# Graph attention with the scores computed turned: keys stationary and unprojected, queries moving, row maxima spread over the partitions by a product with ones

### What is the reference?

```python
# x: (2048, 256) f32; adj: (2048, 2048) f32 of zeros and ones; W_stack: (2, 256, 512)
def _gat_layer(x, W, adj):
    proj = x @ W
    Wh, Ws = jnp.split(proj, 2, axis=-1)
    scores = Wh @ Ws.T
    a = jax.nn.softmax(scores, axis=-1) * adj
    out = a @ Wh
    out = out + x
    return jax.nn.leaky_relu(out, 0.01)
...
x = _layernorm(x + _L0_gnn_ref(x, adj, L0_gnn_W_stack), axis=-1)      # two layers of it
x = _layernorm(x + _L1_gnn_ref(x, adj, L1_gnn_W), axis=-1)            # normalised (A+I) @ x @ W, relu
x = _layernorm(x + _L2_gnn_ref(x, adj, ...), axis=-1)                 # (adj/deg) @ x @ Wn' + x @ Ws' + b, relu
x = _layernorm(x + _L3_gnn_ref(x, adj, ...), axis=-1)                 # adj @ (relu(adj @ (x @ W1) + b1) @ W2) + b2
```

### What does the change do?

The quick path is rewritten as a program of its own (`quick_program`); the path for an adjacency that is not exact in bf16 is a second program after it. With M = Wq Ws', scores = x M x', so the keys are the rows of x transposed, without a projection. M is computed once per layer, from weights that TensorE turns. The queries x M are projected transposed, in groups of 512 rows, and the values directly from x, in matmuls of 256 columns.

Attention goes by groups G of 512 queries and units of two key tiles (2 x 128 keys by 512 queries, 1024 columns a partition, 32 units a layer). Keys are stationary, queries move: the scores come out turned, keys on the partitions. ScalarE copies each unit from PSUM to SBUF (`keep_scores`), VectorE keeps a running maximum over the units in SBUF, the four 128x128 pieces of it are turned, reduced, put on a diagonal and spread over the partitions by a product with a matrix of ones (`broadcast`). VectorE subtracts (`shift`), ScalarE does exp, VectorE or GpSimd adds to a running sum, GpSimd multiplies with the turned mask (bf16, loaded with a transposing DMA), ScalarE and VectorE split, and TensorE multiplies (`attend`): per key tile and query tile three matmuls of 256 columns. The turns of the probabilities are gone. The scores of unit s + 10 are computed ahead of the sums of unit s. The four running outputs leave PSUM by one copy a group. The adjacency's bf16 halves are cast by ScalarE, which also sums the degree; the count of inexact low halves reads the adjacency a second time. The first sums of block 1 are placed between the last units, and the widening of the first four turned adjacency tiles moves to ScalarE. The helper `exact3` (three matmuls for each pair) is unchanged.

```diff
+WIDE = ("V0_0", "G0_0", "S0", "S1", "S2", "S3", "S4", "S5", "G0_1", "S6", "S7", "V0_1", "S8", "V0_2", "S9", "G0_2",
+        "S10", "S11", "V0_3", "S12", "S13", "G0_3", *(f"S{u}" for u in range(14, 32)),
+        "G1_0", "S32", "S33", "S34", "S35", "V1_0", "S36", "S37", "G1_1",
+        "V1_1", "G1_2", "S38", "S39", "V1_2", "V1_3", "G1_3", *(f"S{u}" for u in range(40, 64)))
+WIDE_SPLIT = tuple(name for name in WIDE if name[0] != "S")
+
...
+    def sum_on_gpsimd(u):
+        l, _, p = unit(u)
+        return p in ((1, 3, 5) if l == 0 else (1, 2, 3, 5, 6))
...
+    def gpsimd(pool):
+        def add_up(u):
+            if not sum_on_gpsimd(u):
+                return
+            pool.wait_ge(s_exp, u + 1)
+            ge(pool, s_sumv, units_summed(u - 1, False))
+            ge(pool, s_sump, units_summed(u - 1, True))
+            nc.gpsimd.tensor_tensor(rtot[:, :, :], rtot[:, :, :], prob[u % 2][:, :, :], ALU.add).then_inc(s_sump, 1)
+
+        def mask_unit(u):
+            n = u // 2
+            pool.wait_ge(s_piece[n % 3], 16 * (n // 3 + 1))
+            pool.wait_ge(s_exp, u + 1)
+            if sum_on_gpsimd(u):
+                pool.wait_ge(s_sump, units_summed(u, True))
+            else:
+                pool.wait_ge(s_sumv, units_summed(u, False))
+            tiles = slice(2 * (u % 2), 2 * (u % 2) + 2)
+            nc.gpsimd.tensor_tensor(prob[u % 2][:, :, :], prob[u % 2][:, :, :], mask[n % 3][:, tiles, :],
+                                    ALU.mult).then_inc(s_msk, 1)
...
+    def scalar(act):
+        def keep_scores(u):
+            act.wait_ge(s_wide, nth(WIDE, f"S{u}"))
+            ge(act, s_sub, u - PAIRS + 1)
+            copy(sT[u % PAIRS][:, :, :],
+                 wide[WIDE.index(f"S{u}") % 2].rearrange("p (a n) -> p a n", a=2)).then_inc(s_taken, 1)
+
+        def exp(u):
+            act.wait_ge(s_sub, u + 1)
+            nc.scalar.activation(prob[u % 2][:, :, :], prob[u % 2][:, :, :], ACT.Exp).then_inc(s_exp, 1)
+
+        def hi(u):
+            act.wait_ge(s_msk, u + 1)
+            ge(act, s_att, u - 1)
+            if u == 0:
+                act.wait_ge(s_m, 2)
+            copy(ph[u % 2][:, :, :], prob[u % 2][:, :, :]).then_inc(s_hi, 1)
+
+        def keep_out(G):
+            act.wait_ge(s_att, PAIRS * (G + 1))
+            ge(act, s_z, TPC * G)
+            copy(outs[:, :, :], outb[:, :].rearrange("p (a d) -> p a d", a=TPC)).then_inc(s_out, 1)
...
+    def vector(dve):
+        def chunk_max(u):
+            G, p = u // PAIRS, u % PAIRS
+            if p == 0:
+                return
+            dve.wait_ge(s_taken, nth(WIDE, f"S{u}"))
+            if p == 1:
+                ge(dve, s_bc, G)
+                first = sT[0]
+            else:
+                dve.wait_ge(s_max, maxima(u - 1))
+                first = rmax
+            nc.vector.tensor_tensor(rmax[:, :, :], first[:, :, :], sT[p][:, :, :], ALU.max).then_inc(s_max, 1)
+
+        def max_halves(G):
+            dve.wait_ge(s_max, (PAIRS - 1) * (G + 1))
+            nc.vector.tensor_tensor(rmax[:, 0, :], rmax[:, 0, :], rmax[:, 1, :], ALU.max).then_inc(s_mhalf, 1)
+
+        def group_max(G):
+            dve.wait_ge(s_mturn, G + 1)
+            nc.vector.reduce_max(gmax, ob0.rearrange("p (a n) -> p a n", a=TPC), AX.X).then_inc(s_gmax, 1)
+
+        def diagonal(G):
+            dve.wait_ge(s_gmax, G + 1)
+            nc.vector.tensor_tensor(rmax[:, 1, :].rearrange("p (a n) -> p a n", a=TPC),
+                                    ident[:, None, :].broadcast_to([P, TPC, P]),
+                                    gmax[:, :, None].broadcast_to([P, TPC, P]), ALU.mult).then_inc(s_diag, 1)
+
+        def shift(u):
+            dve.wait_ge(s_bc, u // PAIRS + 1)
+            if u < 2:
+                dve.wait_ge(s_wt, u + 1)
+            ge(dve, s_hi, u - 1)
+            ge(dve, s_lo, u - 1)
+            nc.vector.tensor_tensor(prob[u % 2][:, :, :], sT[u % PAIRS][:, :, :],
+                                    ob0[:, None, :].broadcast_to([P, 2, CH]), ALU.subtract).then_inc(s_sub, 1)
+
+        def add_up(u):
+            if sum_on_gpsimd(u):
+                return
+            dve.wait_ge(s_exp, u + 1)
+            if u % PAIRS == 0:
+                ge(dve, s_narrow, nth(NARROW, f"s{u // PAIRS - 1}") if u else 0)
+                nc.vector.tensor_copy(rtot[:, :, :], prob[u % 2][:, :, :]).then_inc(s_sumv, 1)
+                return
+            ge(dve, s_sumv, units_summed(u - 1, False))
+            ge(dve, s_sump, units_summed(u - 1, True))
+            nc.vector.tensor_tensor(rtot[:, :, :], rtot[:, :, :], prob[u % 2][:, :, :], ALU.add).then_inc(s_sumv, 1)
+
+        def lo(u):
+            dve.wait_ge(s_hi, u + 1)
+            ge(dve, s_att, u - 1)
+            if u == 0:
+                dve.wait_ge(s_m, 2)
+            rest(pl[u % 2][:, :, :], prob[u % 2][:, :, :], ph[u % 2][:, :, :]).then_inc(s_lo, 1)
...
+    def tensor(pe):
+        def score_weight(l):
+            pe.wait_ge(s_wth, l + 1)
+            pe.wait_ge(s_wtl, l + 1)
+            for o in range(KT):
+                os = slice(o * P, (o + 1) * P)
+                last = exact3(ob0[:, o * D:(o + 1) * D], [(wt_h[l][:, 0, c, os], wt_l[l][:, 0, c, os],
+                                                           wt_h[l][:, 1, c, :], wt_l[l][:, 1, c, :])
+                                                          for c in range(KT)])
+            last.then_inc(s_m, 1)
+
+        def values(l, j):
+            name = f"V{l}_{j}"
+            rows_ready(l, j)
+            if l == 0:
+                pe.wait_ge(s_wql, 1)
+            elif j == 0:
+                pe.wait_ge(s_wql, 2)
+            wide_free(name)
+            rows = rows_b if l else rows_a
+            for i in range(TPC):
+                at = slice(i * P, (i + 1) * P)
+                last = exact3(wide[WIDE.index(name) % 2][:, i * D:(i + 1) * D],
+                              [(rows[:, j, 0, k, at], rows[:, j, 1, k, at], wqh[:, k, :], wql[:, k, :])
+                               for k in range(KT)])
+            last.then_inc(s_wide, 1)
+
+        def queries(l, g):
+            name = f"G{l}_{g}"
+            rows_ready(l, g)
+            if l == 0:
+                pe.wait_ge(s_ml, 1)
+            elif g == 0:
+                pe.wait_ge(s_ml, 2)
+            wide_free(name)
+            rows = rows_b if l else rows_a
+            for o in range(KT):
+                os = slice(o * P, (o + 1) * P)
+                last = exact3(wide[WIDE.index(name) % 2][:, o * CH:(o + 1) * CH],
+                              [(mh[:, k, os], ml[:, k, os], rows[:, g, 0, k, :], rows[:, g, 1, k, :])
+                               for k in range(KT)])
+            last.then_inc(s_wide, 1)
+
+        def score(u):
+            name = f"S{u}"
+            l, g, p = unit(u)
+            rows, query = (rows_b, rows_a) if l else (rows_a, rows_b)
+            rows_ready(l, p // 2)
+            pe.wait_ge(s_low, nth(WIDE_SPLIT, f"G{l}_{g}"))
+            wide_free(name)
+            for h in range(2):
+                j, i = (2 * p + h) // TPC, (2 * p + h) % TPC
+                at = slice(i * P, (i + 1) * P)
+                last = exact3(wide[WIDE.index(name) % 2][:, h * CH:(h + 1) * CH],
+                              [(rows[:, j, 0, k, at], rows[:, j, 1, k, at], query[:, g, 0, k, :], query[:, g, 1, k, :])
+                               for k in range(KT)])
+            last.then_inc(s_wide, 1)
+
+        def max_turned(G):
+            pe.wait_ge(s_mhalf, G + 1)
+            if G:
+                pe.wait_ge(s_sub, PAIRS * G)
+            else:
+                pe.wait_ge(s_mkept, 1)
+            for i in range(TPC):
+                last = turn(ob0[:, i * P:(i + 1) * P], rmax[:, 0, i * P:(i + 1) * P])
+            last.then_inc(s_mturn, 1)
+
+        def broadcast(G):
+            pe.wait_ge(s_diag, G + 1)
+            mm(ob0, ones[:, :], rmax[:, 1, :], True, True).then_inc(s_bc, 1)
+
+        def attend(u):
+            l, g, p = unit(u)
+            pe.wait_ge(s_lo, u + 1)
+            pe.wait_ge(s_low, nth(WIDE_SPLIT, f"V{l}_{p // 2}"))
+            if p == 0:
+                pe.wait_ge(s_x0l, NCH)
+                ge(pe, s_out, u // PAIRS)
+            for h in range(2):
+                j = 2 * p + h
+                for i in range(TPC):
+                    at = slice(i * P, (i + 1) * P)
+                    dst = outb[:, i * D:(i + 1) * D]
+                    mm(dst, ph[u % 2][:, h, at], val[:, j, 0, :], j == 0 and i % 2 == 0, False)
+                    mm(dst, ph[u % 2][:, h, at], val[:, j, 1, :], False, False)
+                    last = mm(dst, pl[u % 2][:, h, at], val[:, j, 0, :], False, j == NT - 1 and i % 2 == 1)
+            last.then_inc(s_att, 1)
...
+        for s in range(UNITS):
+            l, G = s // PER, s // PAIRS
+            lead = PER - LEADS <= s < PER
+            turning = s % PAIRS == PAIRS - 2
+            if s == PER:
+                values(1, 1)
+                queries(1, 2)
```

(218 more changed lines are left out.)

5069 lines of the change are left out of this document (3001 added, 2068 removed), and 3 rows, old and new, of the table NARROW.

### What did one profiled run look like?

One profiled execution on the slowest core, in us unless ns is written; L12 is line 12 of the kernel. 1 busy time (PEld: TensorE's weight loads), 2 busy tenths in 40 slices (PEclk: granted clock), 3 DMA queues, 4 the chain that ended last, 5 costly groups with the idle time before them and its releaser, 6 DMA issues.

```text
span 730.6 us, 13229 instructions
## 1 busy us (share of the span) xinstructions
PE 718.5 (98%) x3978; PEld 611.8 (84%) x3978; DVE 482.6 (66%) x1111; ACT 337.1 (46%) x785; POOL 324.7 (44%) x346
## 2 busy tenths in 40 slices
PE   9999999999999999999999999999999999999995
PEld 7888888888888888888888888888777787789985
DVE  3867777777776654655755764763777758876366
ACT  5666565665656455375375375461233422212111
POOL 0157676676766316454455445474665000004200
PEclk9999999999999999999999999999999999999999
DMA  7132424324242201632232232146772322210012
GB/s 273 33 142 103 158 87 146 113 99 160 86 145 85 94 36 59 156 122 84 75 133 81 72 118 99 72 93 139 171 202 76 93 65 59 73 44 2 1 50 68
DMA packets 63139, 72.39 MB, mean 99 GB/s; under 512 B 36336, under 2 KB 56432, under 8 KB 58992
## 3 DMA queue, kind: packets, MB, share of 16 engines
q1 hardware_dynamic: 63088, 71.78, 31.7%
HBM read 46.60 MB, written 16.78 MB: 87 GB/s over the span
## 4 chain that ended last, share of the span: by engine, by line
PE 93%; DVE 2%; ACT 1%; issue 1%; SPq 1%; DMA 1%; POOL 1%; DVEq 0%; POOLq 0%; ACTq 0%
PE scores L1912 39%; PE ob L1912 29%; PE tb L1912 11%; PE tb L2095 7%; PE xb L1912 3%; PE tb L2039 1%; SPq L477 1%; PE tb L1931 1%; DMA self_term_scratch<-rst 0%; PE xb L2120 0%; PE xb L1959 0%; POOL adjr L648 0%; DMA xres<-features_scratch 0%; PE scores L2396 0%; PE xb L2396 0%
## 5 line engine op out<-in xcount | busy, mean ns | idle before, releaser
L671 POOL TENSOR_TENSOR prob<-prob,arow 128x512 f32<-128x512 f32 x128 | 191.8, 1520 | 144.5 <-ACT prob L875 144.4
L1912 PE MATMUL ob<-val,stationary 128*128 128x512 f32 x960 | 186.7, 345 | 0.0
L1912 PEld LDWEIGHTS ob<-val,stationary 128*128 128x128 f32 x960 | 146.7, 189 | 18.4
L1222 DVE TENSOR_TENSOR stationary<-tb,stationary 128x512 fp32r<-128x512 f32 x128 | 85.4, 687 | 57.6 <-ACT stationary L776 56.4
L1912 PE MATMUL scores<-wst_h,whs_h 128*128 128x512 f32 x256 | 102.7, 401 | 0.0
L1912 PE MATMUL scores<-wst_h,whs_l 128*128 128x512 f32 x256 | 100.0, 390 | 0.0
L1912 PE MATMUL scores<-wst_l,whs_h 128*128 128x512 f32 x256 | 99.8, 390 | 0.0
L1319 DVE TENSOR_REDUCE row_values<-scores 128x1 f32<-128x512 f32 x128 | 85.8, 682 | 13.5 <-PE scores L1912 12.0
L776 ACT ACTIVATE stationary<-tb 128x512 fp32r<-128x512 f32 x128 | 72.9, 595 | 42.4 <-PE tb L2095 40.9
L875 ACT ACTIVATE prob<-scores,row_values 128x512 f32<-128x512 f32 x128 | 86.8, 689 | 11.4 <-DVE row_values L1326 11.4
L2095 PE MATMUL tb<-ident,prob 128*128 128x128 f32 x512 | 71.7, 272 | 0.0
(11 more groups left out here) (227 smaller groups left out, 1188.2 us busy)
## 6 DMA issues: line engine op xcount, KB each, us to landing
arow<-in_adj SPq DMA_DIRECT2D x32, 1024.0 KB, 5.2
adjacency_halves<-arow SPq DMA_DIRECT2D x16, 512.0 KB, 3.0
features_scratch<-xs SPq DMA_DIRECT2D x32, 128.0 KB, 1.9
xres<-features_scratch SPq DMA_DIRECT2D x32, 128.0 KB, 2.2
keep<-in_x SPq DMA_DIRECT2D x4, 512.0 KB, 8.0
xres<-in_x SPq DMA_DIRECT2D x16, 128.0 KB, 2.0
self_term_scratch<-rst SPq DMA_DIRECT2D x16, 128.0 KB, 2.0
rin<-self_term_scratch SPq DMA_DIRECT2D x16, 128.0 KB, 2.2
```

The costliest lines, as they stand in the source:

```text
L671: nc.gpsimd.tensor_tensor(prob[u][:, cs], prob[u][:, cs], arow[u][:, cs], ALU.mult).then_inc(g.msk.sem, 1)
L1222: return nc.vector.tensor_tensor(dst, v, h.bitcast(F32), ALU.subtract)
L1912: return nc.tensor.matmul(o, l, r, start=start, stop=stop)
```

### What were the times without the change?

| what | before |
|---|---|
| median of three runs | 730.42 us |
| the profiled execution's span | 730.6 us |
| TensorE busy in it | 718.5 us (98%), 3978 matmuls |
| VectorE, ScalarE, GpSimd busy | 482.6, 337.1, 324.7 us |
| 60 to 240 us of the span, layer 0: PE, DVE, ACT, POOL busy | 180.0, 131.8, 108.1, 126.4 us |
| 300 to 480 us, layer 1: PE, DVE, ACT, POOL busy | 180.0, 109.5, 100.8, 89.9 us |
| 480 to 560 us, end of attention and start of block 1: PE, DVE, ACT, POOL busy | 78.6, 51.5, 24.5, 52.9 us |
| chain that ended last | PE 93%, DVE 2%, ACT 1%, issue 1% |

### What was predicted before the run?

TensorE was taken to bound the attention layers: its sum, 730 - 51 + 17, about 696 us, plus 8 us of waits within groups and 6 us at the start and between layers, gave 710 us, range 690 to 732.

### Faster or slower?

Slower: a run takes 27.9% more time than it did.

The median went from 730.5 us (730.18 to 730.87, four runs) to 933.58 us (931.68 to 937.8, four runs): a ratio of 1.2789, 95% interval 1.2757 to 1.282. The kernel became 203 us slower. The forecast was 710 us.

A forecast was written before the change was run, and what follows sets the result against it.

The forecast's parts named there:

- VectorE's 5 to 6 us of passes: Attention: VectorE's passes plus per-group work were put at 5 to 6 us a unit, close to TensorE.
- TensorE's 5.8 us a unit: Attention: a unit was said to take about 5.8 us of TensorE, which would not stay full.
- 8 us for waits within the groups: Attention: 8 us added to TensorE's sum for waits within the groups of queries.
- its way to the other side: Attention: VectorE's SBUF passes, slowed beside GpSimd, take 1.7 us each, a unit 6.5 us, total about 747 us; slower: 0.15.
- 557 ns for 256 columns with both operands in SBUF: VectorE in attention: measured time from the kernel before, used to say a 1024-column pass may take more than 1.3 us.
- 6 us for start and layer change: Start and between layers: 6 us added because a whole group's maxima must be known before the first exp.
- 51 us off and 17 on: TensorE: probability turns (45 us) and value turns (6) go; 80 turns (7), products with ones (7) and M (3) come.
- forecast from block 3: Attention sums: 256-column matmuls at most 0.13 us each, as in block 3, so about 2.9 us a unit, no change.
- The 0.9 us for a product with ones: TensorE: eight plain fp32 products with ones added, estimated at 0.9 us each, 7 us in all.
- 3.0 us for a unit's multiply: GpSimd in attention: multiplying 512 columns takes 1.52 us, so 3.0 us a unit; with additions 4.2 to 4.9 us.
- 1.3 us in the forecast: VectorE in attention: up to four 1024-column passes a unit, 1.3 us each at the 687 ns per 512 from PSUM.
- The rival that the length of the chain on one buffer (exp, sum, mask, split) sets the pace: Attention, posed with the follow-up runs, no chance given: with two probability buffers, fills would stay within 20 us of 934.

### Why was the prediction wrong?

The kernel went from 730.5 to 933.6 us, where 710 us was forecast, in a range of 690 to 732.

**The main cause.** VectorE's passes with both operands in SBUF and GpSimd's instructions that read SBUF do not run at the same time; the later one stands still until the earlier one is over. Before the change the large VectorE passes of attention read PSUM: the split of the turned probabilities took 673 to 694 ns in all 128 cases, 93 of which overlapped a GpSimd instruction. The change puts scores and probabilities into SBUF. Then the running maximum averages 2.29 us and the low part (what the high part leaves of the probabilities) 2.05 us, against 1.22 us undisturbed, and the 68 of these 120 passes that start while a GpSimd instruction runs all end 1.08 to 1.09 us after it. With the mask multiply and GpSimd's 32 running sums replaced by fills (1.9 us each pair, against 2.1 to 2.4 us) the kernel took 802.0 us, and with that GpSimd work left out altogether 802.9 us; the reads alone cost 131 us of the 203. With the maximum reading PSUM, and nothing left out, it took 862.7 us. The Trainium skill, SBUF — State Buffer, section "SBUF: two separate sides", says that the pair of ports which the two engines share is an exclusive lock, taken also by a VectorE operation "with two SBUF inputs (only against a GpSimd op that reads SBUF)". All these runs agree: beside fills such a pass takes at most 1.23 us, beside reads up to 3.2 us, and with one operand in PSUM at most 1.22 us.

**The step that failed.** The prediction laid VectorE's 5 to 6 us of passes beside TensorE's 5.8 us a unit as if both ran freely, added 8 us for waits within the groups, and left passes slowed to 1.7 us each to its way to the other side, at 747 us. Two things were wrong. A slowed pass is not a longer pass but a wait for the rest of GpSimd's instruction, 2.2 to 2.9 us. And the time of a unit is not the largest of the engines' sums but one trip round a loop: subtraction, exp, copy of the next scores, maximum, low part (which frees the buffer of the next subtraction), and that subtraction. Without GpSimd's reads a trip takes most often 6.1 to 6.3 us in layer 0, and with the turns of the groups a unit averages 7.1 us in layer 0 and 7.2 us in layer 1; with the reads it is 9.1 and 9.4 us. VectorE's own sum without them, 4.8 us a unit in layer 0, was even below the forecast. The loop is read from the timelines; no run changed it by itself.

**A row that already showed it.** The forecast took 557 ns for 256 columns with both operands in SBUF as a price, from the mean of these passes in the kernel before:

```profile
L1678 DVE SCALAR_TENSOR_TENSOR zb<-zb,xres x32: 412/418/945, 509.2 to 656.3; 128x256 f32<-128x256 f32 x32
```

The mean mixes two cases. The 18 passes from 577 us on meet no GpSimd instruction and take 412 to 424 ns; of the 14 earlier ones, 13 start while a GpSimd instruction runs, and 11 of these take 0.54 to 0.95 us. So the wait, and the 0.42 us of a free pass, stood in the trace of before.

**The other 72 us.** They are there with GpSimd's attention work left out. In that kernel layer 0 takes 217 us from its first to its last sum, against 198 before, layer 1 221 against 210, the start 73 against 49 and the part after attention 252 against 236. At the start ten units of scores are computed ahead of the first sum: TensorE is busy for 63 of the 73 us, against 47 of 49 before. At each turn of a group two steps take 16 us in layer 0 where two units would take 12.5, for the maximum is halved, turned, reduced and spread in between. After attention TensorE's busy time is as before (228 and 227 us), so the 15 us are idle time; its waits there are mostly for VectorE's split products (8.3 of 13.2 us). How much each of these costs by itself was not tried. The prediction had 6 us for start and layer change and none for the end.

**TensorE's sum.** 51 us off and 17 on, giving 696 us, supposed a full clock. The turns did go, and the 256-column sums start 0.12 us apart at full clock, as forecast from block 3. The 0.9 us for a product with ones came from no row, but fits: it is two matmuls that start 0.43 us apart. But the granted clock, 1.00 through all of attention before, averages 0.910 over the whole kernel after and 0.96 with GpSimd's attention work left out. In the changed kernel three such sums take 0.36 us at 488 us and 0.64 us at 499 us, and TensorE's busy time rose from 718.5 to 750.4 us where the forecast had it fall. That did not set the time: with 512 of the sums' matmuls left out the kernel took 933.9 us.

**GpSimd's time.** 3.0 us for a unit's multiply was too high: it took 2.12 to 2.18 us undisturbed. Its mean of 1.52 us per 512 columns before was itself raised, as the times there run from 1.27 to 3.34 us with a median of 1.29. And VectorE's passes of 1024 columns from PSUM, 1.3 us in the forecast (twice 687 ns is 1.37), took 1.22 us. The rival that the length of the chain on one buffer (exp, sum, mask, split) sets the pace is excluded: the fills nearly keep that length and took 802.0 us, and with the maximum reading PSUM units whose sum and multiply both stay on GpSimd took 6.0 to 6.3 us in seven of nine cases in the last three groups of layer 0, as short as without any GpSimd work.

### What carries over to other kernels?

Before moving data from PSUM to SBUF "to free the bank", look at which VectorE passes then read two SBUF operands, and whether GpSimd reads SBUF in that time: a pass then costs about its own time plus what is left of GpSimd's instruction, and GpSimd pays in turn. Leaving the maximum's new scores in PSUM was worth 71 us here (862.7 us), and taking all running sums away from the "idle" GpSimd 26 us (907.9 us), but both together no more than the first (865.9 us). And add up the trip round a loop of engines and buffers, not only each engine's share.

### What did the runs show of the hardware that was not expected?

- The wait for the other engine is shown as busy time, with no releaser: 256 columns took 0.42 or 2.35 us under the same line. Min, median and max (1211/2613/3179 ns) give it away, and so do ends that all lie 1.08 to 1.09 us behind the other engine's; a mean of a group hides it, and so does the list of waits.
- The order of start decides. A pass that waits gets its turn between two GpSimd instructions 0.17 us apart, and the second of these then takes 2.90 us instead of 2.17.
- A VectorE pass with a single SBUF tensor and per-row scalars was held as well: the normalised rows took 394 to 2205 ns in the changed kernel and 392 to 414 ns without GpSimd's work. The four longest, 1.7 to 2.2 us, all ended 0.15 us after a GpSimd multiply. The Trainium skill, SBUF — State Buffer, section "SBUF: two separate sides", names two-port modes as the other taker of the lock, against any GpSimd instruction; five of these passes met a fill and took 454 to 589 ns, each ending 0.14 to 0.15 us after the fill, which agrees, while the mode itself is not shown in the trace.
- TensorE's granted clock went to and fro between its full level of 2.4 GHz and the lower one of 1.2 GHz in attention, where TensorE stood waiting 2.4 to 3.1 us in each unit between 480 and 510 us (mean 0.86 of full in layer 1), and was full from 720 to 840 us, where it was busy all the time.
